# Turning y2 by DMA transposes for batches 1 and 2, with K and the eighth down product ahead of the first up and gate

**Trace summary.** The page is one execution under the profiler, slowest core; times in us unless marked ns, Lnnn a source line. Parts: engine busy times, 40 slices in busy tenths (PEclk is TensorE's granted clock), DMA queues, the critical chain, the costliest instruction groups (busy, mean ns, idle before and its releaser), DMA issues.

```text
span 178.1 us, 2862 instructions
## 1 busy us (share of the span) xinstructions
PE 163.3 (92%) x1083; PEld 120.2 (67%) x1083; DVE 121.5 (68%) x253; ACT 94.6 (53%) x154; POOL 83.9 (47%) x92
## 2 busy tenths in 40 slices
PE   7759979976979989999999999999999999999991
PEld 2449966942748669578887677777777686656571
DVE  0708799857689977748779859677598576553173
ACT  3337585972763457665432567855333516455540
POOL 2291744528569149522383389320912562255400
PEclk9975999999999999999999999999999999999999
DMA  5999990000000000002000000003000000030003
GB/s 153 403 391 365 350 344 7 0 2 4 0 0 2 0 2 4 0 0 90 31 2 0 0 4 0 0 4 118 0 0 4 0 0 0 4 118 0 4 0 118
DMA packets 8334, 11.23 MB, mean 63 GB/s; under 512 B 384, under 2 KB 6656, under 8 KB 8320
## 3 DMA queue, kind: packets, MB, share of 16 engines
q1 hardware_dynamic: 7488, 10.00, 16.3%
q10 hardware_dynamic: 832, 1.05, 1.7%
HBM read 8.95 MB, written 2.10 MB: 62 GB/s over the span
## 4 chain that ended last, share of the span: by engine, by line
PE 67%; DVE 16%; DMA 5%; issue 5%; ACT 2%; DVEq 2%; ACTq 1%; POOL 1%
PE up L980 7%; PE up L973 7%; PE gate L980 7%; PE gate L973 7%; PE down L996 7%; PE down L997 7%; DMA wq_c<-in_wq_dram 5%; DVE hid L675 2%; PE bank_a L936 2%; DVE q_ksum L601 1%; DVE q_sum L604 1%; DVE qz L612 1%; PE down L1023 1%; DVE qz_lo L629 1%; PE bank_a L854 1%
## 5 line engine op out<-in xcount | busy, mean ns | idle before, releaser
L338 POOL TENSOR_TENSOR hid_lo<-hid,hid_hi 128x512 f16<-128x512 f32 x27 | 31.7, 1175 | 57.2 <-ACT hid_hi L454 57.2
L675 DVE SCALAR_TENSOR_TENSOR hid<-silu,hid_scale,gate 128x512 f32<-128x512 f32 x31 | 23.1, 746 | 19.2 <-PE gate L980 10.8
L454 ACT CAST hid_hi<-hid 128x512 f16<-128x512 f32 x31 | 19.2, 619 | 26.9 <-DVE hid L675 25.7
L448 ACT ACTIVATE silu<-up,up_scale 128x512 f32<-128x512 f32 x32 | 21.9, 686 | 20.2 <-PE up L980 20.2
L996 PE MATMUL down<-qdT,hid_hi 128*128 128x256 f16 x128 | 29.6, 273 | 0.0
L997 PE MATMUL down<-qdT,hid_lo 128*128 128x256 f16 x128 | 29.6, 273 | 0.0
L980 PE MATMUL up<-y2T_lo,quT 128*128 128x512 f16 x64 | 19.2, 379 | 1.7 <-DVE y2T_lo L665 1.7
L973 PE MATMUL up<-y2T_hi,quT 128*128 128x512 f16 x64 | 19.4, 381 | 0.0
L973 PE MATMUL gate<-y2T_hi,qgT 128*128 128x512 f16 x64 | 19.0, 379 | 0.0
L980 PE MATMUL gate<-y2T_lo,qgT 128*128 128x512 f16 x64 | 19.0, 379 | 0.0
L325 POOL TENSOR_TENSOR y_lo<-y,y_hi 128x256 fp32r<-128x256 f32 x16 | 12.1, 785 | 7.6 <-ACT y_hi L406 7.6
(11 more groups left out here) (231 smaller groups left out, 382.1 us busy)
## 6 DMA issues: line engine op xcount, KB each, us to landing
xt_raw<-in_xt_dram SPq DMA_DIRECT2D x3, 512.0 KB, 10.5
x_all<-in_x_dram SPq DMA_DIRECT2D x3, 512.0 KB, 11.4
out_dram<-x_all SPq DMA_DIRECT2D x3, 512.0 KB, 2.9
wu_raw<-in_w_up_dram SPq DMA_DIRECT2D x1, 1024.0 KB, 9.0
wg_raw<-in_w_gate_dram SPq DMA_DIRECT2D x1, 1024.0 KB, 11.2
wd_raw<-in_w_down_dram SPq DMA_DIRECT2D x1, 1024.0 KB, 13.2
x_all<-in_x_dram SPq DMA_DIRECT2D x2, 256.0 KB, 4.4
xt_raw<-in_xt_dram ACTq DMA_DIRECT2D x2, 256.0 KB, 5.9
```

The source lines that it names most:

```text
L338: nc.gpsimd.tensor_tensor(hid_lo[:, i], hid[:, i], hid_hi[:, i], ALU.subtract).then_inc(s_hid_lo, 1)
L448: nc.scalar.activation(silu[:, e % 2], up_ps[e % 2][:], ACT.Silu, scale=up_scale[:]).then_inc(s_silu, 1)
L454: nc.scalar.copy(hid_hi[:, e % HID_BUFS], hid[:, e % HID_BUFS]).then_inc(s_hid_hi, 1)
L675: nc.vector.scalar_tensor_tensor(hid[:, e % HID_BUFS], silu[:, e % 2], hid_scale[:], gate_ps[e % 2][:], ALU.mult, ALU.mult).then_inc(s_hid, 1)
```

**Old kernel.**

| | before |
|---|---|
| median of three runs | 179.57 us (178.81 to 179.86) |
| the profiled execution: its own time | 179.91 us |
| span in its profile | 178.1 us |
| TensorE (PE) busy | 163.3 us, 92% |
| VectorE (DVE) busy | 121.5 us, 68% |
| ScalarE (ACT) busy | 94.6 us, 53% |
| GpSimd (POOL) busy | 83.9 us, 47% |
| PE's share of the chain that ended last | 67% |

**Task.**

```python
# x: (4, 512, 256) fp32; 16 heads of 16; FFN width 1024
def attn(x):                       # linear attention
    Q = relu(x @ Wq.T + bq) * decay
    K = relu(x @ Wk.T + bk) * decay
    V = x @ Wv.T + bv
    KV = sum over n of K (outer) V, per head
    Z = 1 / (Q . sum(K) + 1e-6)
    return (Q @ KV * Z) @ Wo.T + bo

def ffn(x):                        # ternary weights: clip(round(W/s), -1, 1) * s, s = mean|W| + 1e-8
    up, gate = x @ wu.T, x @ wg.T
    return (silu(up) * gate) @ wd.T

x = x + attn(layernorm(x))
x = x + ffn(layernorm(x))          # y2 is this second layernorm
```

**Patch.** For batches 1 and 2, y2 is split into its fp16 high and low parts before it is turned, and each part is turned by two DMA transposes of two token tiles each, issued by SyncE. The turned parts get two buffers, by the parity of the batch. TensorE then does the seventh down product, K of the batch after and the eighth down product ahead of the first up and gate, and the orders of ScalarE and VectorE follow that. Batches 0 and 3 are still turned by TensorE.

```diff
-        y2T_hi = sb("y2T_hi", [DH, SEQ], F16)
-        y2T_lo = sb("y2T_lo", [DH, SEQ], F16)
+        y2_hi = sb("y2_hi", [T, D], F16)
+        y2_lo = sb("y2_lo", [T, D], F16)
+        y2T_hi = sb("y2T_hi", [2, T, DH, P], F16)
+        y2T_lo = sb("y2T_lo", [2, T, DH, P], F16)
...
+        def by_dma(b):
+            return 0 < b < LAST
...
+            def turn_by_dma(b):
+                for done, src, dst, turned in ((s_y2_hi, y2_hi, y2T_hi, s_hi_turned), (s_y2_lo, y2_lo, y2T_lo, s_lo_turned)):
+                    for j in range(2):
+                        t = slice(2 * j, 2 * j + 2)
+                        sp.wait_ge(done, (b - 1) * 2 + j + 1)
+                        sp.dma_start_transpose(dst[:, b % 2, t].rearrange("p t h n -> p (t h) n"),
+                                               flat(src[:, t])).then_inc(turned, 16)
+
             for b in range(LAST):
+                if by_dma(b + 1):
+                    turn_by_dma(b + 1)
                 sp.wait_ge(s_out, b * 2 + 2)
...
+            def high_of_y2(b):
+                for j, done in enumerate((s_y2_dve, s_y2_act)):
+                    act.wait_ge(done, b + 1)
+                    nc.scalar.mul(y2_hi[:, 2 * j:2 * j + 2], y2[:, 2 * j:2 * j + 2], ACT_SCALE).then_inc(s_y2_hi, 1)
...
                 if b:
-                    silu_of_up(0, b)
-                    high_of_hidden(0, b)
                     high_of_y(a)
                     high_of_k(0, a)
                     high_of_k(1, a)
+                    silu_of_up(0, b)
+                    high_of_hidden(0, b)
...
-                silu_of_up(7, b)
-                norm2(a)
-                high_of_hidden(7, b)
-                high_of_y2T(a)
+                if by_dma(a):
+                    norm2(a)
+                    silu_of_up(7, b)
+                    high_of_y2(a)
+                    high_of_hidden(7, b)
+                else:
+                    silu_of_up(7, b)
+                    norm2(a)
+                    high_of_hidden(7, b)
+                    high_of_y2T(a)
...
+            def low_of_y2(b):
+                for j in range(2):
+                    t = slice(2 * j, 2 * j + 2)
+                    dve.wait_ge(s_y2_hi, (b - 1) * 2 + j + 1)
+                    nc.vector.scalar_tensor_tensor(y2_lo[:, t], y2[:, t], ACT_SCALE, y2_hi[:, t],
+                                                   ALU.mult, ALU.subtract).then_inc(s_y2_lo, 1)
...
                 if b:
-                    hidden(0, b)
-                    finish(b - 1)
                     for t in range(T):
                         evict_k(t, a)
+                    finish(b - 1)
+                    hidden(0, b)
...
-                low_of_hidden(b)
-                norm2(a)
-                hidden(7, b)
-                low_of_y2T(a)
+                if by_dma(a):
+                    norm2(a)
+                    low_of_hidden(b)
+                    hidden(7, b)
+                    low_of_y2(a)
+                else:
+                    low_of_hidden(b)
+                    norm2(a)
+                    hidden(7, b)
+                    low_of_y2T(a)
...
-                        pe.wait_ge(s_y2T_lo, (b - 1) * DH + j + 1)
+                        pe.wait_ge(s_mv2, b)
                     project_pair(j, ps, wk_hi, wk_lo, s_kps, b)
...
+                        if e == 0 and by_dma(b):
+                            pe.wait_ge(s_hi_turned, b * 32)
...
+                        if e == 0 and by_dma(b):
+                            pe.wait_ge(s_lo_turned, b * 32)
...
                 up_gate(0, b)
-                if b:
-                    down(E - 1, b - 1)
-                    project_k(a)
                 up_gate(1, b)
...
-                turn_y2(a)
-                down(6, b)
+                if by_dma(a):
+                    down(6, b)
+                    project_k(a + 1)
+                    down(E - 1, b)
+                else:
+                    turn_y2(a)
+                    down(6, b)
```

More of the change, by code:

```diff
@@ L196, in preln_block @@
         s_y2T, s_y2T_hi, s_y2T_lo = sem("y2T_ps"), sem("y2T_hi_done"), sem("y2T_lo_done")
+        s_y2_hi, s_y2_lo = sem("y2_hi_done"), sem("y2_lo_done")
+        s_hi_turned, s_lo_turned = sem("hi_turned_by_dma"), sem("lo_turned_by_dma")
         s_up, s_gate, s_silu, s_hid, s_hid_hi, s_hid_lo, s_down = (
@@ L256, in proj_groups, with by_pe @@
             return t + 1 if b == 0 else T + 2 * (b - 1) + t // 2 + 1
+        def by_dma(b):
+            return 0 < b < LAST
+        def by_pe(b):
+            return 1 if b else 0
         def wait_hid_low(engine, e, b):
@@ L442, in high_of_y2T @@
                 for h in range(DH):
-                    act.wait_ge(s_y2T, b * DH + h + 1)
-                    nc.scalar.mul(y2T_hi[:, h], y2T_ps(h, b)[:], ACT_SCALE).then_inc(s_y2T_hi, 1)
+                    act.wait_ge(s_y2T, by_pe(b) * DH + h + 1)
+                    nc.scalar.mul(y2T_hi[:, b % 2, :, h], y2T_ps(h, b)[:].rearrange("p (t n) -> p t n", n=P),
+                                  ACT_SCALE).then_inc(s_y2T_hi, 1)
+            def high_of_y2(b):
+                for j, done in enumerate((s_y2_dve, s_y2_act)):
+                    act.wait_ge(done, b + 1)
+                    nc.scalar.mul(y2_hi[:, 2 * j:2 * j + 2], y2[:, 2 * j:2 * j + 2], ACT_SCALE).then_inc(s_y2_hi, 1)
             def silu_of_up(e, b):
@@ L663, in low_of_y2T @@
                 for h in range(DH):
-                    dve.wait_ge(s_y2T_hi, b * DH + h + 1)
-                    nc.vector.scalar_tensor_tensor(y2T_lo[:, h], y2T_ps(h, b)[:], ACT_SCALE, y2T_hi[:, h],
-                                                   ALU.mult, ALU.subtract).then_inc(s_y2T_lo, 1)
+                    dve.wait_ge(s_y2T_hi, by_pe(b) * DH + h + 1)
+                    nc.vector.scalar_tensor_tensor(y2T_lo[:, b % 2, :, h], y2T_ps(h, b)[:].rearrange("p (t n) -> p t n", n=P),
+                                                   ACT_SCALE, y2T_hi[:, b % 2, :, h], ALU.mult, ALU.subtract).then_inc(s_y2T_lo, 1)
+            def low_of_y2(b):
[4 more added lines that the diff above has]
+                                                   ALU.mult, ALU.subtract).then_inc(s_y2_lo, 1)
             def hidden(e, b):
@@ L970, in high @@
                     for d in range(DH):
-                        if e == 0:
-                            pe.wait_ge(s_y2T_hi, b * DH + d + 1)
-                        mm(ps[e % 2][:], w[:, d, part(e, P)], y2T_hi[:, d], start=d == 0, stop=False)
+                        if e == 0 and by_dma(b):
+                            pe.wait_ge(s_hi_turned, b * 32)
+                        elif e == 0:
+                            pe.wait_ge(s_y2T_hi, by_pe(b) * DH + d + 1)
+                        mm(ps[e % 2][:], w[:, d, part(e, P)], y2T_hi[:, b % 2, :, d], start=d == 0, stop=False)
                 def low(n):
@@ L977, in low @@
                     for d in range(DH):
-                        if e == 0:
-                            pe.wait_ge(s_y2T_lo, b * DH + d + 1)
-                        last = mm(ps[e % 2][:], w[:, d, part(e, P)], y2T_lo[:, d], start=False, stop=d == DH - 1)
+                        if e == 0 and by_dma(b):
+                            pe.wait_ge(s_lo_turned, b * 32)
+                        elif e == 0:
+                            pe.wait_ge(s_y2T_lo, by_pe(b) * DH + d + 1)
+                        last = mm(ps[e % 2][:], w[:, d, part(e, P)], y2T_lo[:, b % 2, :, d], start=False, stop=d == DH - 1)
                     last.then_inc(done, 1)
```

**Predicted.** The prediction took TensorE to bound the kernel at the boundaries; removing the turns at two boundaries, 2 x 0.87 = 1.7 us with nothing new waiting, gave 177.8 us, range 177.2 to 184.0 us.

**Effect.** The kernel now needs 0.61% more time.

The kernel after the change takes 180.03 us (median of 9, 179.76 to 180.93) against 179.03 us (9 runs) of the kernel before. The ratio is 1.0061, with an interval of 1.0043 to 1.0079: slower by 1.0 us. The two profiled executions differ less, 178.1 and 178.4 us of span: the one before was already 0.51 us later at the first boundary (76.36 against 75.85 us), after a lower granted TensorE clock from 10 to 20 us (0.58 and 0.74 in the two halves, against 0.76 and 0.90). So the comparison is made from the boundaries on, by TensorE's rows.

A forecast was written before the change was run, and what follows sets the result against it.

The forecast's parts named there:

- That TensorE bounds the boundary, and that taking the turns off it is worth 0.87 us there,: First turn of y2 to second up and gate: TensorE rows almost without gap, 7.22 us; removing the turns saves 0.87 us.
- That 4.65 us of other work cover the transposes, so that high parts are wanted at 118.3 us and low ones at 119.1 us,: TensorE before first up and gate: seventh down, K, eighth down (0.87 + 2.91 + 0.87 us) need no turned y2.
- That the last low part is split by 115.7 us: ScalarE after the norm's scales at 111.61 us: second high half estimated at 114.9 us, second low half at 115.7 us.
- That a transpose behaves like the 256 KB store, so that the last low one, with 3.4 us between its data and its use, lands in time,: DMA before up and gate: the store lands in 2.2 us, each transpose moves half of that, so nothing new waits.
- The strongest other way: Four transposes on one queue, 2.2 us each: last lands at 123.1 us, 4.0 us late; each boundary loses 3.1 us.
- The chance of 0.35 for slower: Whole kernel: chance given to a slower time, beside 0.52 for faster and 0.13 for the same.

**Why the prediction was wrong.**

Forecast were 177.8 us and a gain of 1.7 us, from 179.57 us (three runs); measured were 180.03 us and a loss of 1.0 us, against 179.03 us (nine runs). The time lies inside the stated range of 177.2 to 184.0 us only because that range reached far towards the other way; the direction was wrong. The main cause: a DMA transpose held SyncE's queue for about 1.26 us, with 64, 128 or 256 KB alike, and four of them per batch put the last low one 2.4 us behind its data (data at 115.41 us, issue at 117.78 us). TensorE, which bounds the kernel there, then stands for 1.30 us at the first boundary and 1.42 us at the second, more than the 0.87 us that the turns had taken. With two transposes per batch in place of four, and the same bytes, the kernel took 177.13 us; with all transposes left out it took 176.80 us.

- **That TensorE bounds the boundary, and that taking the turns off it is worth 0.87 us there,** was right: by TensorE's rows it was 0.90 us at each boundary with all transposes left out and the new order kept. That kernel was 2.2 us faster than before (176.80 against 178.99 us), so 0.4 us more than the boundaries give; with two merged transposes per batch it was 1.9 us faster.
- **That 4.65 us of other work cover the transposes, so that high parts are wanted at 118.3 us and low ones at 119.1 us,** was right within 0.2 us: 118.10 us and 118.96 us.
- **That the last low part is split by 115.7 us,** was right: 115.41 us (114.13 + 1.28).
- **That a transpose behaves like the 256 KB store, so that the last low one, with 3.4 us between its data and its use, lands in time,** is the step that failed. The landing was near (2.5 us against 2.2 us), but the sum began the last transpose when its data were ready and left out the queue: three others were ahead of it, for 1.26 us each. The store was the wrong row to take this from: a store of 512 KB, four times the bytes of a transpose, holds the queue for only 0.38 us. The missing term is 2.4 us per boundary.
- **The strongest other way, four transposes in line at 2.2 us each and 185.8 us,** had the right mechanism, and its size was off: in line they are 1.26 us apart, not 2.2 us, since one is issued before the one ahead of it has landed. The sum with the measured numbers is 1.30 + 1.42 - 2 x 0.87 = 1.0 us slower, which is what was measured. The chance of 0.35 for slower was low for a queue of four whose hold the prediction took from no row.

Two rivals are out. That a low transpose is slow by itself: with the high ones left out, the low ones were in time and the kernel took 177.62 us. That the hold is the moving of data: with half the bytes in each of eight transposes per batch the hold was still 1.28 us each, and the kernel took 193.74 us.

The Trainium skill, "DMA: Bandwidth & Descriptors", section "Rules for kernel authors", advises to put many small transfers together into a large one. The runs here agree: eight, four and two transposes per batch took 193.74, 180.03 and 177.13 us.

**What to carry to other kernels.**

A DMA has three prices: how long its issue holds the queue, how long it takes to land, and what it moves. Where several stood in line here, the first one counted, and it is read from the queue's own rows, for the same kind of DMA. It was fixed per instruction for the three sizes run, so splitting a transpose to start its first half earlier (0.6 us won) delayed the last half by more (two further holds of 1.26 us). And work moved off a bounding engine is free only if its last piece lands before that engine wants it; what to compute is the end of the queue, not the latency of one piece.

**What the runs showed of the hardware.**

A DMA transpose from SBUF to SBUF held its queue for 1.18 to 1.34 us with 64, 128 or 256 KB, and landed about 2.4, 2.5 and 3.2 us after its issue began. The Trainium skill, "VectorE: DVE Perf Modes", section "The three transpose paths", prices a 128x128 bf16 block by DMA at 1309 ns. The holds come out near that figure, but for two, four or eight such blocks (fp16) in one instruction; no run here turned a single one.

With the DMA engines full, two transposes of 256 KB each moved 180 to 212 GB/s at a share of 0.99 to 1.11 of these engines' time, where the plain store of the kernel before moved 349 GB/s at 1.05 (121 to 122 us):

```profile
121.00:122.00 1.00, 1.00 (x7) 0.45 (x5) 0.95 (x3) 0.27 (x2) 0.00 (x0) 1.00 1.05 349
```

The Trainium skill, "Advanced Engine Details and Errata", section "X-Bar Transpose (TRN2)", has transposes as fast as regular DMAs; these rows show 0.5 to 0.6 of the plain store's rate, and for this kernel the rows count.

TensorE's clock turned a long wait into a longer one. With eight transposes per batch, half the data in each, it stood idle from 127.62 us to 131.82 us; the granted clock (last but two column) fell meanwhile to 0.50, the lower level of 1.2 GHz, and stayed there for the next four us:

```profile
126.00:128.00 2.00, 1.04 (x4) 0.31 (x4) 0.16 (x1) 0.00 (x0) 0.00 (x0) 1.00 0.17 33
128.00:130.00 2.00, 0.00 (x0) 0.00 (x0) 0.00 (x0) 0.00 (x0) 0.00 (x0) 0.76 0.32 66
130.00:132.00 2.00, 0.18 (x1) 0.13 (x2) 0.00 (x0) 0.00 (x0) 0.00 (x0) 0.50 0.29 74
132.00:134.00 2.00, 2.00 (x6) 0.66 (x5) 0.26 (x1) 0.69 (x1) 0.00 (x0) 0.50 0.69 229
134.00:136.00 2.00, 2.00 (x7) 0.70 (x6) 1.09 (x2) 1.17 (x2) 0.78 (x1) 0.54 0.00 0
136.00:138.00 2.00, 2.00 (x17) 1.85 (x16) 1.35 (x2) 0.76 (x2) 0.37 (x1) 1.00 0.00 0
```

Five pairs of products took 4.14 us (131.82 to 135.96) where they take 2.16 us at the higher level (5 x 0.43), 2.0 us lost at this boundary. At the first boundary the same five took 4.24 us (86.73 to 90.97), 2.1 us lost. That kernel took 193.74 us, 13.7 us more than the kernel after the change: its longer waits for the transposes are 9.6 us of this, and the two losses at the lower clock the other 4.1 us. After the waits of 1.30 and 1.42 us in the kernel after the change, the granted clock stayed at 1.00.
